# Gathering MoE expert weights in pieces of four chunks instead of two

**Profiler page.** One profiled execution on the slowest core, in us unless ns is written; L12 is line 12 of the kernel. 1 busy time (PEld: TensorE's weight loads), 2 busy tenths in 40 slices (PEclk: granted clock), 3 DMA queues, 4 the chain that ended last, 5 costly groups with the idle time before them and its releaser, 6 DMA issues.

```text
span 3562.5 us, 45889 instructions; the slowest of 8 cores (3529.0 to 3562.5 us)
## 1 busy us (share of the span) xinstructions
PE 2874.8 (81%) x15953; PEld 1514.2 (43%) x16236; DVE 1031.4 (29%) x1487; ACT 1256.2 (35%) x1909; POOL 828.1 (23%) x852
## 2 busy tenths in 40 slices
PE   5479878764999899989999999431789988979984
PEld 5423322232666566666666666110321222234442
DVE  3234322240000000000000000377464545433553
ACT  2135266501222222222222222011456777605541
POOL 0210000016555454545555553111000000000000
PEclk7589865686999999999999999655986787789997
DMA  9820100058398992939298510654210000080004
GB/s 306 150 48 1 29 1 1 24 185 148 62 189 146 158 177 53 178 54 201 49 187 155 105 37 13 201 178 138 33 25 1 1 1 1 3 241 24 1 15 151
DMA packets 173378, 326.89 MB, mean 92 GB/s; under 512 B 83084, under 2 KB 84348, under 8 KB 172518
## 3 DMA queue, kind: packets, MB, share of 16 engines
q0 software_dynamic: 124016, 179.56, 29.6%
q1 hardware_dynamic: 49142, 144.38, 12.1%
HBM read 893.75 MB, written 86.51 MB: 275 GB/s over the span
## 4 chain that ended last, share of the span: by engine, by line
PE 63%; issue 10%; DVE 8%; DMA 7%; ACT 5%; DVEq 2%; another core or an unknown queue 1%; ACTq 1%; POOL 1%; SPq 1%; POOLq 0%
PE psC L918 10%; PE psB L903 7%; PE psA L903 7%; PE psD L918 5%; DMA w1t<-moe_w,cstf 3%; PE psB L1114 2%; DMA x_mid<-xw 2%; PE psA L772 2%; ACT pbuf L1292 2%; PE psB L772 2%; PE psC L747 1%; PE psA L1027 1%; PE psD L838 1%; PE psD L1042 1%
## 5 line engine op out<-in xcount | busy, mean ns | idle before, releaser
L918 PE MATMUL psC<-xT,w1t 128*128 128x256 bf16 x3928 | 516.6, 275 | 66.8 <-DMA w1t<-moe_w,cstf 54.0
L657 POOL DMA_INDIRECT w2t<-moe_w,cstf x368 | 364.9, 992 | 532.4 <-PE psB L903 319.0
L1239 ACT ACTIVATE h1r<-psC,bias 128x256 bf16<-128x256 f32 x491 | 232.0, 474 | 696.9 <-PE psC L918 630.7
L918 PEld LDWEIGHTS psC<-xT,w1t 128*128 128x128 bf16 x3928 | 386.0, 99 | 215.3 <-issue 73.1
L903 PE MATMUL psA<-w2t,h1r 128*128 128x512 bf16 x1380 | 421.2, 382 | 50.0 <-DVE yst L1587 45.3
L903 PE MATMUL psB<-w2t,h1r 128*128 128x512 bf16 x1392 | 424.2, 382 | 4.2
L653 POOL DMA_INDIRECT w1t<-moe_w,cstf x368 | 364.9, 992 | 112.1 <-issue 111.8
L1573 DVE COPY xT<-psD 128x1024 bf16<-128x1024 bf16 x46 | 31.8, 691 | 924.8 <-PE psD L891 892.2
L918 PE MATMUL psD<-xT,w1t 128*128 128x256 bf16 x1960 | 257.7, 275 | 20.1 <-ACT h1r L1239 13.9
L1239 ACT ACTIVATE h1r<-psD,bias 128x256 bf16<-128x256 f32 x245 | 116.2, 474 | 364.0 <-PE psD L918 300.8
L918 PEld LDWEIGHTS psD<-xT,w1t 128*128 128x128 bf16 x1960 | 192.6, 99 | 94.1 <-issue 23.0
(11 more groups left out here) (477 smaller groups left out, 4398.6 us busy)
## 6 DMA issues: line engine op xcount, KB each, us to landing
y_sorted<-yst SPq DMA_DIRECT2D x46, 512.0 KB
x_sorted<-zrow SPq DMA_DIRECT2D x46, 256.0 KB, 3.8
xrw<-x_sorted SPq DMA_DIRECT2D x46, 256.0 KB
xtf<-x SPq DMA_DIRECT2D x4, 2048.0 KB, 21.3
xn_rows<-scrf SPq DMA_DIRECT2D x16, 512.0 KB, 8.1
fx<-x SPq DMA_DIRECT2D x16, 512.0 KB, 5.1
x_mid<-fx SPq DMA_DIRECT2D x16, 512.0 KB, 3.7
xtf<-x_mid SPq DMA_DIRECT2D x16, 512.0 KB
```

Of the source, the lines that this page charges most:

```text
L657: e.indirect_dma_start(out=w2t.ap()[:, 2048 * g:2048 * g + 2048], out_offset=None, in_=di["moe_w2"], in_offset=off, bounds_check=last_row, ...
L918: ins = e.matmul(up_ps(n), w1s(fc, kc), xTs(b, kc), start=(kc == 0), stop=(kc == 7))
L1239: e.activation(out=h1r[n % 8].ap(), in_=up_ps(n), func=AF.Gelu, bias=bias3.ap()[:, n:n + 1], scale=1.0).then_inc(sem("gelu"), 1)
```

**Old kernel.**

| what | value |
| --- | --- |
| time, median of 3 runs | 3564.69 us (3551.76 to 3898.39) |
| profiled execution: its time | 3564.05 us |
| profiled execution: span of the slowest core (core 2) | 3562.5 us |
| spans of the 8 cores | 3529.0 to 3562.5 us |
| PE busy | 2874.8 us (81%) |
| GpSimd (POOL) busy | 828.1 us (23%) |
| gathers of w1t, of w2t in the program | 368 each, 992 ns each on POOL |
| blocks of the MoE on core 2 | from about 812 to about 2190 us |

**Task.**

```python
x = x + performer_attention(xn) + moe(xn)      # layer 0, xn = layernorm(x)
x = x + causal_attention(xn) + cycles(xn)      # layer 1

def moe(xn):                       # E = 8 experts, F = 4096, H = 1024
    topk_vals, topk_idx = top_k(xn @ Wr.T + br, 2)
    topk_w = softmax(topk_vals)
    for e in range(E):
        cw = sum(topk_w * (topk_idx == e))
        y = gelu(xn @ W1[e].T + b1[e]) @ W2[e].T + b2[e]
        out += cw * y
    return layernorm(out + xn)
```

**Patch.** A row of `moe_w1` and `moe_w2` in DRAM holds 4096 float32 instead of 2048 (same bytes in all, half as many rows), so a gather fills four chunks of a weight, 1 MB of bf16, where it filled two. Each gather has its own semaphore, which reaches 16 a block instead of 32, and waits until block `b - 1` is through four chunks instead of two. The order stays w1 piece, w2 piece, w1 piece, and so on. The matmuls are untouched.

```diff
-ROWS = NE * 2048
+ROWS = NE * 1024
...
-    d["moe_w1"] = cc(W1.reshape(NE, 16, 2, 128, 8, 128).transpose(0, 1, 5, 2, 4, 3).reshape(NE * 2048, 2048))
+    d["moe_w1"] = cc(W1.reshape(NE, 8, 4, 128, 8, 128).transpose(0, 1, 5, 2, 4, 3).reshape(NE * 1024, 4096))
...
         for b in range(NBK):
-            for g in range(16):
-                off = bass.IndirectOffsetOnAxis(widx[:, 16 * b + g:16 * b + g + 1], 0)
+            for g in range(8):
+                off = bass.IndirectOffsetOnAxis(widx[:, 8 * b + g:8 * b + g + 1], 0)
 
                 if b > 0:
-                    e.wait_ge(sem("up_mm"), 32 * (b - 1) + 2 * g + 2)
-                e.indirect_dma_start(out=w1t.ap()[:, 2048 * g:2048 * g + 2048], out_offset=None, in_=di["moe_w1"],
-                                     in_offset=off, bounds_check=last_row, oob_is_err=False).then_inc(sem("w1_%d" % (g // 2)), 16)
+                    e.wait_ge(sem("up_mm"), 32 * (b - 1) + 4 * g + 4)
+                e.indirect_dma_start(out=w1t.ap()[:, 4096 * g:4096 * g + 4096], out_offset=None, in_=di["moe_w1"],
+                                     in_offset=off, bounds_check=last_row, oob_is_err=False).then_inc(sem("w1_%d" % g), 16)
                 if b > 0:
-                    e.wait_ge(sem("down_mm"), 32 * (b - 1) + 2 * g + 2)
-                e.indirect_dma_start(out=w2t.ap()[:, 2048 * g:2048 * g + 2048], out_offset=None, in_=di["moe_w2"],
-                                     in_offset=off, bounds_check=last_row, oob_is_err=False).then_inc(sem("w2_%d" % (g // 2)), 16)
+                    e.wait_ge(sem("down_mm"), 32 * (b - 1) + 4 * g + 4)
+                e.indirect_dma_start(out=w2t.ap()[:, 4096 * g:4096 * g + 4096], out_offset=None, in_=di["moe_w2"],
+                                     in_offset=off, bounds_check=last_row, oob_is_err=False).then_inc(sem("w2_%d" % g), 16)
...
         def down(b, fc):
             if fc % 4 == 0:
-                e.wait_ge(sem("w2_%d" % (fc // 4)), 32 * (b + 1))
+                e.wait_ge(sem("w2_%d" % (fc // 4)), 16 * (b + 1))
...
                 if fc % 4 == 0:
-                    e.wait_ge(sem("w1_%d" % (fc // 4)), 32 * (b + 1))
+                    e.wait_ge(sem("w1_%d" % (fc // 4)), 16 * (b + 1))
```

More of the change, by code:

```diff
@@ L74, in _prep_common @@
     W1 = np.asarray(i["L0_ffn_W1"], np.float32)
-    d["moe_w1"] = cc(W1.reshape(NE, 16, 2, 128, 8, 128).transpose(0, 1, 5, 2, 4, 3).reshape(NE * 2048, 2048))
+    d["moe_w1"] = cc(W1.reshape(NE, 8, 4, 128, 8, 128).transpose(0, 1, 5, 2, 4, 3).reshape(NE * 1024, 4096))
     W2 = np.asarray(i["L0_ffn_W2"], np.float32)
-    d["moe_w2"] = cc(W2.transpose(0, 2, 1).reshape(NE, 16, 2, 128, 1024).transpose(0, 1, 3, 2, 4).reshape(NE * 2048, 2048))
+    d["moe_w2"] = cc(W2.transpose(0, 2, 1).reshape(NE, 8, 4, 128, 1024).transpose(0, 1, 3, 2, 4).reshape(NE * 1024, 4096))
     d["moe_b1"] = cc(np.asarray(i["L0_ffn_b1"], np.float32).reshape(NE, 32, 128).transpose(0, 2, 1).reshape(NE * 128, 32))
@@ L149, in build_nc @@
     inp("moe_wrT", (8, 128, 8)); inp("moe_br", (1, 8))
-    inp("moe_w1", (ROWS, 2048)); inp("moe_w2", (ROWS, 2048))
+    inp("moe_w1", (ROWS, 4096)); inp("moe_w2", (ROWS, 4096))
     inp("moe_b1", (NE * 128, 32)); inp("moe_b2", (8, 1024))
@@ L242, in build_nc @@
     SLOT_O = calloc(32)
-    IDX_O = calloc(NBK * 16)
+    IDX_O = calloc(NBK * 8)
     BIDX_O = calloc(NBK)
@@ L270, in build_nc @@
     slots = i32v(SLOT_O, 32)
-    widx = i32v(IDX_O, NBK * 16)
+    widx = i32v(IDX_O, NBK * 8)
     bidx = i32v(BIDX_O, NBK)
@@ L1486, in dve_program @@
         e.tensor_tensor(out=chg[:, 1:NBK], in0=eb[:, 1:NBK], in1=eb[:, 0:NBK - 1], op=OP.not_equal)
-        e.tensor_scalar(out=base, in0=eb, scalar1=2048.0, scalar2=float(2 * ROWS), op0=OP.mult, op1=OP.add)
+        e.tensor_scalar(out=base, in0=eb, scalar1=1024.0, scalar2=float(2 * ROWS), op0=OP.mult, op1=OP.add)
         e.drain()
@@ L1490, in dve_program @@
         e.drain()
-        e.tensor_tensor(out=widx.rearrange("p (b g) -> p b g", g=16), in0=base.unsqueeze(2).to_broadcast([128, NBK, 16]),
-                        in1=rowgv.unsqueeze(1).to_broadcast([128, NBK, 16]), op=OP.add)
+        e.tensor_tensor(out=widx.rearrange("p (b g) -> p b g", g=8), in0=base.unsqueeze(2).to_broadcast([128, NBK, 8]),
+                        in1=rowgv[:, 0:8].unsqueeze(1).to_broadcast([128, NBK, 8]), op=OP.add)
         e.scalar_tensor_tensor(out=bidx, in0=eb, scalar=128.0, in1=pcolv.to_broadcast([128, NBK]), op0=OP.mult, op1=OP.add)
```

**After the run.** Run time went down by 0.66%.

| | before | after |
| --- | --- | --- |
| time, median | 3564.69 us in 3 runs | 3551.74 us in 20 runs |
| ratio, after to before | | 0.9934, 95% interval 0.991 to 0.9958 |
| profiled execution: its time, span of the slowest core | 3564.05 us, 3562.5 us (core 2) | 3556.58 us, 3555.0 us (core 5) |
| mean span of the 8 cores | 3546.3 us | 3528.3 us |

The ratio compares 20 runs of each kernel taken alternately: 0.66% less, 23.5 us of 3565 (15 to 32 us). In a second comparison the same two kernels came to 0.9961 (0.9918 to 1.0005), about 14 us less. The gain is small, and clear of noise in the first comparison only.

What follows compares the result with a forecast made beforehand. PE was taken to run at its own pace except at expert switches, bound by the DMA engines. Four stalls gave 7 us, the first load up to 3: 10 us, less where the last W2 piece becomes the wait; 3557 us, 3538 to 3576.

Steps and rivals of the forecast that it cites:

- 1.7 us at each of four switches of expert: Where PE waits for the last W1 piece at an expert switch: it lands 1.7 us earlier, 7 us over four stalls.
- 3 us in the first load: First load of expert weights: its W1 pieces land 3.1 us earlier, which gives up to 3 us.
- 1.4 us off for a later start of the load: Load at an expert switch: starting later but with a gap closed, it ends 1.4 us later, net.
- 99 us: Load of one expert's 16.8 MB of weights: claimed to take 99 us before and after the change.
- the four waits of one core: PE's stalls near the end of a new expert's first block on the profiled core: 5.17, 5.10, 4.15 and 1.93 us.
- longer rows and fewer gathers buy nothing: Weight gathers: no cost by the row for longer rows to save; GpSimd's halved work is hidden behind its waits.
- the later release: First gather of an expert switch: released after four chunks instead of two, 3.5 us later.
- a gap of 2.1 us in the load: Before, the second gather waits for the down product until 8.7 us, its forerunner done at 6.6; pieces of 6.2 us close this.

**Why the prediction was right or wrong.**

The forecast was 3557 us, 7.7 us less, with 10 us of gain in the MoE: 1.7 us at each of four switches of expert, and 3 us in the first load. The median, 3551.74 us, lies inside the range, and within 2% was right. The size was not: the ratio is 0.9934 (0.991 to 0.9958), 23.5 us. The direction and the place were right, the gain is about three times the forecast, and the interval leaves the forecast 7.7 us out. The step that failed is the 1.7 us of a switch. It took 1.4 us off for a later start of the load, which did not happen, and left out the clock; after the long loads a switch was worth 3.3 us (2.3 in a second profile).

**The main cause.** A load of an expert's weights took 91 to 110 us, more than the 58.5 us of a block, and where it was long, PE waited near the end of the new expert's first block for the last four chunks of W1. The old order put a W2 piece between the two halves of that group; the new one has the group whole ahead of its W2 piece. Waits for W1 after the first block fell from 17.1 to 0.4 us a core, and the stretch from the first gather to the last down product, mean of the 8 cores, from 1422.8 to 1409.5 us (1413.0 in a second profile). With short rows and all gathers as before, and only the last four gathers of a block reordered (W1, W1, W2, W2), it fell to 1409.5 us as well. With the change in place and only its last two gathers swapped, it rose to 1441.7 us.

**Where the waits are.** The prediction gave every load 99 us and took the four waits of one core as they were. The 56 loads of the eight cores before fall in two kinds: 25 ran almost wholly beside a load of the neighbouring core, took 107.2 us and made PE wait 5.15 us each; the other 31 took 96.8 us, with 0.26 us of wait. The first block after one of the 25 took 65.7 us, and 62.4 with the change (63.4 in the second profile): 3.3 us (2.3) a switch, where 1.7 were forecast. After the other 31 the block grew from 59.0 to 59.5 us, with the waits for token rows told of below.

**Right: longer rows and fewer gathers buy nothing that these runs resolve.** The first load runs at 170 GB/s written before and 169 after, and GpSimd's 366 us less work became waiting for PE.

**Right: the first load gives 3 us.** Its block ends at 102.2 us instead of 106.0. But the last W1 piece does that: with only the last four gathers reordered, the first up product starts no earlier, and the block still ends at 102.9 us.

**Wrong: the later release.** I held that the first gather of a switch would be released 3.5 us later, and that closing a gap of 2.1 us in the load would give only part of it back, leaving 1.7 of the 3.1 us that the last W1 piece gains. GpSimd's instructions on core 5, where block 2 starts at 982.08 us before and 981.05 us after, show no such delay. Before, the last gather of the old block and the first two of the load (start, us, ..., idle before):

```profile
988.22 0.99 POOL L657 DMA_INDIRECT w2t<-moe_w,cstf  x1 [1.23 <-PE psB L903]
989.48 0.99 POOL L653 DMA_INDIRECT w1t<-moe_w,cstf  x1 [0.27 <-issue]
993.69 0.99 POOL L657 DMA_INDIRECT w2t<-moe_w,cstf  x1 [3.22 <-PE psB L903]
```

After:

```profile
987.19 0.99 POOL L657 DMA_INDIRECT w2t<-moe_w,cstf  x1 [4.70 <-PE psB L903]
988.44 0.99 POOL L653 DMA_INDIRECT w1t<-moe_w,cstf  x1 [0.27 <-issue]
996.13 0.99 POOL L657 DMA_INDIRECT w2t<-moe_w,cstf  x1 [6.70 <-PE psB L903]
```

The first gather of the load goes out 7.4 us into the block in both. It stands behind the last W2 gather of the block's own set, which waits for the last down product of the block before, and that lags three chunks. Two chunks or four, both are done by then. The packets begin 10.7 and 10.6 us into the block, and a load takes 101.5 and 101.3 us, mean of all switches. The gap was not there either: the weight queue stood idle for 0.3 us a load before and 0.1 after. So there was nothing to take off the 3.1 us.

**Wrong: a switch is worth its wait alone.** The term of 1.7 us a switch left out the clock. A wait of 5.54 us was followed by half speed and lost 8.2 us in all. Time at 1.2 GHz after the first block fell from 16.2 to 7.3 us a core. Of this PE was idle for 2.8 and 0.5 us, so the clock gave back about (13.4 - 6.8) / 2 = 3.3 us. The Trainium skill, page "TensorE: Matmul & The Clock Gate", section "HAM oscillation — how this bites in real kernels", describes waits for DMA that send PE back to the low clock each time; the matmuls after this wait agree, though not every wait here did so: before, a core had 5.4 waits for W1 in the mean and its clock fell 3.5 times.

**Missed, against me: the token rows.** PE now waits 11.3 us a core for the next block's rows at chunk 16, because their packets take turns with weight packets of twice the size: in one such load on core 5 the rows came at 63 GB/s before and 39 after. Most of this is not a loss: with the rows loaded ahead of the stores, that wait went, 8.2 us for W1 took its place, and the stretch fell by 7.1 us (3.6 against the other profile of the changed kernel). The load sets the time at which chunk 28 can start, and a wait ahead of it is largely hidden in it.

**The sum.** Waits of 17.1 us became 0.4 + 11.3 us, 5.4 us less; with 3.3 us of clock and 3.8 us in the first block that makes 12.5, and the stretch shows 13.3. I forecast 10, so on the mean core the forecast was not far off, in part because the waits for rows, a cost that it did not have, stood against the clock, a gain that it did not have either; that the two came out near each other is luck. The step from there to 23.5 us for the slowest core is only partly accounted for. Cores 2 to 5, which had 23.2 us of waits for W1, gained 17.8 us in the stretch (13.0 in the second profile), the other four, with 11.1 us, gained 8.8 (6.6); the longest stretch fell by 17.8 us. The remaining 6 us are within the interval, and the second comparison of the two kernels gave only 14 us in all; no run here tells whether they are real.

**What to carry to other kernels.**

Where compute waits for a group of transfers, look at what stands in the queue between the group's members: putting the awaited piece ahead of one that is needed later gives the gain of larger transfers without making any. Before counting a relaxed or tightened wait, look at which instruction stands in front of it in the same program; that one may already hold it. Before taking one length for all transfers, look at what the neighbouring core moves at the same time: here only the loads beside a neighbour's load were long enough for the order to matter. When a wait disappears, look for where the same bound turns up next, and count the clock that each wait costs.

**What the runs showed of the hardware that was not expected.**

Indirect gathers of rows of 16 KB read and 8 KB written moved no faster than those of 8 KB read and 4 KB written: 12.16 and 12.22 MB written in 72 us. Larger packets do change how two queues share the engines: with one packet in turn, the other queue's rate fell from 63 to 39 GB/s when the weight packets doubled, with its own packets unchanged.

The length of a load went with what one other core did: 107.2 us in the mean beside a load of the neighbouring core (0 and 1, 2 and 3, 4 and 5, 6 and 7), 96.8 us for the others, and no such relation with any other core. No run separated the two on purpose.
